# Sums of the last feature tile moved straight to their places, and three token tiles projected ahead in place of five

### What is the reference?

```python
q = (x @ Wq.T + bq).reshape(b, l, h, hd).transpose(0, 2, 1, 3)   # k and v likewise
scores = jnp.einsum('bhqd,bhkd->bhqk', q, k) / math.sqrt(hd)
scores = jnp.where(causal, scores, -jnp.inf)
att = jax.nn.softmax(scores, axis=-1)
out = jnp.einsum('bhqk,bhkd->bhqd', att, v)
out = out.transpose(0, 2, 1, 3).reshape(b, l, d)
attn = out @ Wo.T + bo
x = _layernorm(x + attn)
# linear layer
amax = jnp.max(jnp.abs(x2), axis=-1, keepdims=True)
x_scale = jnp.maximum(amax, 1e-08) / QMAX
x_q = jnp.clip(jnp.round(x2 / x_scale), -128.0, QMAX).astype(jnp.int8)
acc = lax.dot_general(x_q, weight_q, ...)            # int32
ffn = acc * x_scale * weight_scale[None, :] + bias
x = _layernorm(x + ffn)
```

### Which lines change?

For the last feature tile alone, `move_last` moves the 16 equal rows of each sum straight to `outsum`, with the values: six transfers for a group in place of two, in four groups. `move_sums`, `send` and `spread` of this tile are gone. `scaled_last` waits for the twelve transfers of one sequence, takes the reciprocal of all 128 x 512 elements in place, and then multiplies. TensorE projects three token tiles ahead (0, 1, 2) in place of five; token tiles 3 and 4 are projected through all four feature tiles after the last `attn_r`.

```diff
@@ -180,6 +180,7 @@
         pool_step = sem("pool_step")
         recips_out, recips_in = sem("recips_out"), [[sem(f"recips_in{m}_{b}") for b in range(B)] for m in range(KC)]
         apart = {"PE": sem("pe_apart"), "Pool": sem("pool_apart")}
+        last_in, last_recip = [sem(f"last_in{b}") for b in range(B)], sem("last_recip")
         recip_done, attn_f_done, attn_hi_done, attn_done = (
             sem("recip_done"), sem("attn_f_done"), sem("attn_hi_done"), sem("attn_done"))
         wo_loaded, late_loaded = sem("wo_loaded"), sem("late_loaded")
@@ -268,6 +269,18 @@
                     sp.dma_start(outsum[32 * r:32 * r + 32, m, 0, b * L:(b + 1) * L],
                                  pv_sb[p:p + GH * HD, r, :]).then_inc(out_moved[r], 16)
 
+            def move_last(n, r):
+
+                sp.wait_ge(pv_copied, n + 1)
+                for b in range(B):
+                    p, c = 2 * GH * HD * b, slice(b * L, (b + 1) * L)
+                    for hh in range(GH):
+                        at_sum = p + 3 * HD * hh
+                        sp.dma_start(outsum[32 * r + HD * hh:32 * r + HD * (hh + 1), KC - 1, 1, c],
+                                     pv_sb[at_sum:at_sum + HD, r, :]).then_inc(last_in[b], 16)
+                    sp.dma_start(outsum[32 * r:32 * r + 32, KC - 1, 0, c],
+                                 pv_sb[p + HD:p + HD + GH * HD, r, :]).then_inc(last_in[b], 16)
+
             def move_sums(m):
 
                 for hh, p in ((0, 0), (1, 3 * HD)):
@@ -329,7 +342,7 @@
                     send(0, 2)
                 if r == 2:
                     spread(0, 2)
-            move_out(NG - 4, 0, KC - 1)
+            move_last(NG - 4, 0)
             send(2, 3)
             set_rows(NG - 1, 3)
             spread(2, 3)
@@ -337,15 +350,11 @@
             sp.wait_ge(staged[3], 64 * KC)
             sp.dma_start(wf_words[:, :, :], WfT.rearrange("(k p) n -> p k n", p=P)).then_inc(late_loaded, 16)
             sp.dma_start(bo_all[:, :], bo.partition_broadcast(P)).then_inc(late_loaded, 16)
-            move_out(NG - 3, 1, KC - 1)
+            move_last(NG - 3, 1)
             sp.wait_ge(v_copied, NG)
             sp.dma_start(xb[:, :, :], x.rearrange("(t p) n -> p t n", p=P)).then_inc(xb_loaded, 16)
-            move_out(NG - 2, 2, KC - 1)
-            sp.wait_ge(pv_copied, NG)
-            move_sums(KC - 1)
-            move_out(NG - 1, 3, KC - 1)
-            send(KC - 1, KC)
-            spread(KC - 1, KC)
+            move_last(NG - 2, 2)
+            move_last(NG - 1, 3)
             sp.dma_start(fb_all[:, :], fb.partition_broadcast(P)).then_inc(scale_loaded, 16)
             sp.dma_start(ws_all[:, :], ws.partition_broadcast(P)).then_inc(scale_loaded, 16)
             for t in range(T // P):
@@ -527,15 +536,16 @@
             pe.wait_ge(wo_done, KC)
             for m in range(KC - 1):
                 pe.wait_ge(attn_done, B * (m + 1))
-                for t in (0, 1, 3, 4, 2):
+                for t in range(3):
                     if m == 0 and t == 2:
                         pe.wait_ge(pv_copied, NG)
                     out_proj(t, m, m + 1)
             pe.wait_ge(attn_done, B * (KC - 1) + 1)
-            for t in range(4):
+            for t in range(3):
                 out_proj(t, KC - 1, KC)
+            out_proj(3, 0, KC)
             pe.wait_ge(attn_done, B * KC)
-            out_proj(4, KC - 1, KC)
+            out_proj(4, 0, KC)
             pe.wait_ge(wf_done, 1)
             for t in range(NT):
                 transposes(t)
@@ -746,6 +756,15 @@
                 for r in range(4):
                     dve.wait_ge(out_moved[r], 32 * (m + 1) + 16)
                 dve.wait_ge(recips_in[m][b], 16)
+                nc.vector.tensor_tensor(attn_f[:, m, 2, c], outsum[:, m, 0, c], outsum[:, m, 1, c],
+                                        ALU.mult).then_inc(attn_f_done, 1)
+
+            def scaled_last(b):
+
+                m, c = KC - 1, slice(b * L, (b + 1) * L)
+                dve.wait_ge(last_in[b], 3 * 16 * 4)
+                nc.vector.reciprocal(outsum[:, m, 1, c], outsum[:, m, 1, c]).then_inc(last_recip, 1)
+                dve.wait_ge(last_recip, b + 1)
                 nc.vector.tensor_tensor(attn_f[:, m, 2, c], outsum[:, m, 0, c], outsum[:, m, 1, c],
                                         ALU.mult).then_inc(attn_f_done, 1)
 
@@ -794,9 +813,8 @@
                 nc.vector.tensor_copy(pv_sb[:, n % 4, :], pv[:, :]).then_inc(pv_copied, 1)
             for b in range(B):
                 attn_lo(2, b)
-            reciprocals(KC - 1, KC)
             for b in range(B):
-                scaled(KC - 1, b)
+                scaled_last(b)
             for b in range(B):
                 attn_lo(KC - 1, b)
```

### Where does the old version spend its time?

How to read it: one execution, slowest core, us unless ns; L and a number is a source line. 1 busy time by engine, 2 the same in 40 slices (tenths; PEclk the granted TensorE clock), 3 DMA queues, 4 the chain that set the end, 5 groups by cost and what they waited for, 6 DMA issues and landing times.

```text
span 285.3 us, 5730 instructions
## 1 busy us (share of the span) xinstructions
PE 246.4 (86%) x1998; PEld 150.6 (53%) x2000; DVE 186.6 (65%) x284; ACT 157.8 (55%) x238; POOL 96.7 (34%) x187
## 2 busy tenths in 40 slices
PE   2999999989979999997999989899789946894651
PEld 1888888867746454454555544445234834662120
DVE  2456733326797677786778779667954248889983
ACT  5348754100026577766768767657589215576462
POOL 5000000300134244545244454424633771334641
PEclk9999999999975899999999999989859997599555
DMA  6665004480042465664577666665159140001022
GB/s 200 210 214 150 0 0 96 96 140 0 2 96 52 87 132 120 119 111 88 104 132 131 129 124 177 150 110 168 32 165 301 45 147 1 0 37 40 37 83 102
DMA packets 15746, 29.47 MB, mean 103 GB/s; under 512 B 3696, under 2 KB 4976, under 8 KB 15728
## 3 DMA queue, kind: packets, MB, share of 16 engines
q1 hardware_dynamic: 15728, 29.24, 43.2%
HBM read 11.80 MB, written 2.23 MB: 49 GB/s over the span
## 4 chain that ended last, share of the span: by engine, by line
PE 62%; DVE 15%; DMA 8%; SPq 6%; ACT 5%; issue 3%; POOL 1%; DVEq 0%; POOLq 0%
PE slot L372 16%; PE pv L453 14%; PE slot L437 10%; PE slot L412 8%; PE pv L372 5%; DVE z L869 3%; ACT probs L588 3%; PE mt L372 3%; PE slot L500 2%; DMA kr<-slots_k 2%; PE slot L420 2%; DMA outsum<-recips 2%; DVE y L860 2%; DVE negmax L736 2%; DMA qr<-negrows 2%
## 5 line engine op out<-in xcount | busy, mean ns | idle before, releaser
L736 DVE TENSOR_REDUCE negmax<-slot 128x2 f32<-128x1024 f32 (+2 forms) x96 | 97.4, 1044 | 31.2 <-PE slot L420 31.2
L588 ACT ACTIVATE probs<-slot 128x1024 f32<-128x1024 f32 (+1 forms) x96 | 84.3, 884 | 44.3 <-PE slot L437 44.0
L974 POOL TENSOR_SCALAR_AFFINE_SELECT probs<-probs 128x512 f32<-128x512 f32 x64 | 41.3, 646 | 71.0 <-ACT probs L588 71.0
L453 PE MATMUL pv<-probs,v_ring 128*32 128x128 f32 (+3 forms) x512 | 51.4, 479 | 1.5 <-ACT pv_sb L610 0.9
L437 PE MATMUL slot<-qr,kr 51*128 51x512 f32 (+3 forms) x256 | 48.3, 420 | 4.1 <-DMA qr<-negrows 2.7
L412 PE MATMUL slot<-kr,qr 48*128 48x512 f32 (+3 forms) x256 | 47.3, 391 | 2.5 <-DMA kr<-slots_k 0.9
L437 PEld LDWEIGHTS slot<-qr,kr 51*128 51x128 f32 x256 | 23.6, 202 | 39.9 <-DVE negmax L736 20.8
L412 PEld LDWEIGHTS slot<-kr,qr 48*128 48x128 f32 x256 | 25.7, 196 | 11.2 <-ACT probs L588 7.6
L420 PE MATMUL slot<-mask,picks 64*128 64x64 bf16 x512 | 31.0, 201 | 0.0
L372 PE MATMUL slot<-x_hi,w_hi 128*128 128x512 f32 x48 | 19.8, 413 | 5.5 <-DVE x_lo L697 5.5
L420 PEld LDWEIGHTS slot<-mask,picks 64*128 64x128 bf16 x512 | 15.7, 100 | 13.7 <-issue 9.0
(11 more groups left out here) (129 smaller groups left out, 367.6 us busy)
## 6 DMA issues: line engine op xcount, KB each, us to landing
qr<-slots_q SPq DMA_DIRECT2D x32, 192.0 KB, 4.2
kr<-slots_k SPq DMA_DIRECT2D x32, 192.0 KB, 4.5
raw<-in_xT SPq DMA_DIRECT2D x8, 256.0 KB, 4.0
outsum<-pv_sb SPq DMA_DIRECT2D x32, 64.0 KB, 3.9
outsum<-recips SPq DMA_DIRECT2D x8, 256.0 KB
xb<-in_x SPq DMA_DIRECT2D x1, 2048.0 KB, 10.2
out<-res SPq DMA_DIRECT2D x8, 256.0 KB, 2.0
raw<-in_WqT SPq DMA_DIRECT2D x4, 256.0 KB, 3.7
```

The lines of the kernel that those rows point to most:

```text
L453: mm = nc.tensor.matmul(pv[32 * q:32 * q + 32, j * P:L], v_ring[r2][:, b * KC + j, 32 * hh:32 * hh + 32], probs[r2][:, off + s * w:off + ( ...
L588: nc.scalar.activation(o, a, ACT.Exp, scale=HD ** -0.5).then_inc(exp_done, 1)
L736: nc.vector.tensor_reduce(o, a, AX.X, ALU.max, negate=True).then_inc(max_done, 1)
L974: nc.gpsimd.affine_select(out=v, in_=v, compare_op=ALU.is_ge, fill=0.0, base=0, pattern=[[0, S4], [1, P]], channel_multiplier=-1).then_inc ...
```

### How fast was the old version?

| | us |
|---|---|
| median of 3 runs | 292.8 (290.17 to 293.99) |
| the profiled execution, its own time | 287.08 |
| its span | 285.3 |
| PE busy | 246.4 (86%) |
| VectorE busy | 186.6 (65%) |
| ScalarE busy | 157.8 (55%) |
| GpSimd busy | 96.7 (34%) |

### Faster or slower?

Slower: a run takes 1.5% more time than it did.

| | before | after |
|---|---|---|
| median of 20 runs, us | 291.64 (284.80 to 297.36) | 292.43 (288.52 to 299.83) |
| ratio after to before | | 1.0153, 95% interval 1.0099 to 1.0207 |
| the profiled execution, span, us | 285.3 | 289.6 |

The ratio compares only the executions within 1.5% of the fastest of each kernel, the medians stand for all 20. By the ratio the kernel became slower by 1.5%, some 4.4 us (0.0153 x 290); by the means of all 20 it is 2.2 us (293.15 against 290.96). The spans of the two profiles differ by 4.3 us.

What follows compares the result with a forecast made beforehand. A serial chain of transfers and VectorE work was taken to bound the kernel where the change acts. Terms -0.2, +0.5, +0.3 and -1.9 gave about -1.3 us, so 291.5 us, between 288 and 296.5.

Steps and rivals of the forecast that it cites:

- the chain behind the last pv copy: From the last pv copy to the projection: transfers, wide reciprocals and multiplications replace the HBM trip; resumption 234.5 us against 234.71, -0.2.
- the first step of the sum: Last pv copy to resumed projection: the copy's end kept at 221.33 us, resumption at nearly the same time, -0.2 us.
- The six transfers of the third of the last four groups: SyncE's issue at 0.62 us each: 3.7 us for the third group, from about 218.1 to 221.8 us.
- The wide reciprocal: VectorE before the first split: 6.1 ns an element, about 3.3 us for 512, 6.6 us for both sequences.
- the 5.1 of the forecast: Landing of sequence 0's last sums: issue ends at 223.6 us, about 2 us to land, data there at 225.7.
- 8.8: VectorE from data at 225.7 us: reciprocals 6.6, multiplications 1.4, first split 0.6, to 234.3, with gaps 234.5.
- The part behind the resumption: TensorE after the projection resumes: 33 matmuls before the first transpose, +0.5; low-clock first tiles, +0.3; no second idle stretch, -1.9 us.
- The strongest way to slower: After resumption: clock 0.50 through all 33 matmuls, late residual load costing 1 us, about 298 us; slower by over 2% 0.14.

### Why was the prediction wrong?

The prediction was 291.5 us, about 1.3 us faster than before, as the chain behind the last pv copy was to stay as long as before and the part behind it to gain. Measured was a loss of 1.5% (ratio 1.0153, interval 1.0099 to 1.0207), so the direction was wrong.

- **Main cause.** The loss lies between the turn of the last group's maxima (the transpose of the row maxima, behind which SyncE moves them to the scores as rows) and the last pv copy. In the first pair of profiles this stretch took 20.3 us in place of 15.9, while the time from the copy to the resumption of the projection stayed (13.9 against 14.1). TensorE ran the same 118 matmuls in it and was busy for 18.8 us in place of 14.7, since the granted clock was 0.50 for some 20 us and not for 10; it was idle for 1.45 us in place of 1.27. Another execution with all the moves, and five token tiles ahead as before, gave the same (20.5 us, idle 1.64, clock 0.50). So the greater part of the loss goes with a lower clock in the last group. From the turn to the resumption it took 34.2, 34.5 and 34.4 us in three profiles with all the moves in the order of the change, and 30.0, 30.5 and 28.4 in three of the kernel before: 4.7 us by the means, about the 4.4 us of the ratio.
- **The lower clock comes with the change, its trigger is open.** The mean granted clock of whole executions was 0.873 with the change and 0.889 without, measured side by side (6 and 17 executions), and lower by 0.012 to 0.023 in each of the other altered kernels too. 0.01 of it goes with 2.1 us; at the same mean clock the change itself costs an estimated 0.4 us (-0.5 to 1.4). In the last group the mean was 0.68, 0.89 and 1.00 in three executions of before, and 0.51, 0.70 and 0.50 in three with all the moves. It was also 0.50 in a kernel with the rows and the 2 MB load put ahead of the added moves, where TensorE waited no more for the rows and ran the same instructions with the same gaps as before up to the point where the clock rose in one and not in the other. So late rows are not needed for it, and what else lowers it no run shows. The Trainium skill says in "TensorE: Matmul & The Clock Gate", section "What's actually happening", that the low clock is the default and that recent activity of TensorE releases it. By that rule a wait that empties TensorE invites the low clock; the trace agrees in so far as every fall in this stretch came behind some idle time of TensorE, but not in which execution came back first.
- **The smaller part is SyncE's queue.** The change puts 16 more moves of some 0.6 us each into SyncE's one issue queue, 12 of them while the last groups of heads are still at work (the six transfers of the old trip that fall away stood behind the last pv copy), and what matters more stands behind them. Four of them stand ahead of the maxima rows of the last group: the rows were issued 3.4 to 3.9 us behind the turn of those maxima in place of 0.6, and TensorE waited 1.2 to 2.9 us for them in place of 0 to 0.4. At a clock of 0.50 this cost only 0.6 to 0.8 us up to the last copy (20.3 and 20.5 against 19.7 with the rows early), as it mostly took the place of another wait; in an execution at 0.70 TensorE was idle for 1.9 us more. The 2 MB load of the residual input went out 3.6 us later, and the last moves behind it.
- **The step that failed** is the first step of the sum: it took the last pv copy as fixed at about 221 us and counted only what came behind it, so both the issue queue and the clock ahead of it stood at nothing. The six transfers of the third of the last four groups were costed, at 0.62 us each and rightly; the same six of the first were not followed to what stands behind them, the maxima rows. In the trace of before those rows were issued 0.62 us behind the turn, and SyncE's queue had 0.7 us of room there for 2.5 us of transfers, which then took 3.7. The low clock of this stretch was counted as unchanged. The last pv copy came 5.1 us later in the first pair of profiles, 4.35 of them behind the turn: 0.6 to 0.8 by the rows, the rest at the lower clock.
- **Late rows alone can cost time, shown.** With nothing changed in the kernel before but the rows issued 3 us later, behind two weight loads, the ratio was 1.0244 (1.0160 to 1.0328) and TensorE waited 5.5 us for them. With only four transfers of sums put ahead of them the stretch took 32.3 us, with a wait of 3.6 us; the ratio of that kernel, 1.0207, was too wide to decide. In the kernel with the change and the 2 MB load put ahead, the rows were as late and the stretch up to the last copy took the 15.9 us of before.
- **Mending the queue did not bring the time back.** With the rows first in the kernel with the change the last pv copy was early again (15.4 us behind the turn), but SyncE then issued for 17 us on end, the last sums landed 7.85 us behind their issue, after the 2 MB load, and the stretch took 36.1 us; the ratio, 1.019 (0.9995 to 1.0384), leaves open whether that kernel is slower. With the rows and the load both first both holds were gone and the stretch still took 32.4 us, at a clock of 0.50; the ratio was 1.0115 (1.0027 to 1.0202).
- **The chain behind the copy was right in its sum, partly by luck.** Forecast was a resumption at nearly the same distance; the distance was 13.9 and 15.9 us with the change and 14.1, 15.6 and 15.1 before. The wide reciprocal, extrapolated from 64 and 128 elements to 3.3 us, took 3.35 us, and both ran ahead of the first split as forecast. But the data landed 4.2 us behind the start of the last copy and not the 5.1 of the forecast, and VectorE then needed 9.7 us and not 8.8, as its first multiplication took 1.56 us in place of 0.7. And where the last copy came early, the moves still stood behind the load: 20.7 us. The wide reciprocals were never run without the added moves, so their own price is argued from this chain.
- **The part behind the resumption was right in mechanism, small in size.** Forecast were low-clock matmuls first, then the full clock and no second low stretch, worth -1.1 us in all. The clock did that (0.50 at 241 us, 1.00 from 243 to 266 us), and resumption to end took 49.9 us against 50.6, but two other profiles of before took 50.9 and 49.9. With five tiles ahead again in the changed kernel it was 50.4 and the ratio stayed at 1.0207 (1.0076 to 1.0339): TensorE's order is not the cause.
- **Rivals.** The strongest way to slower was named as a low clock after the resumption and a residual load that holds up the last moves by 1 us. The clock was low ahead of it instead, in the last group; the late load was a real hold where the last group ran fast.

### What carries over to other kernels?

When transfers are added to an engine's issue queue, follow that queue forward to the next transfer that another engine waits for, and subtract the added issue time (here 0.6 us each) from the room ahead of it; the trace of before showed 0.7 us of room where 2.5 us were added. Here the replacement gained nothing by itself (13.9 us from the copy to the projection against 14.1), so nothing stood against what the change cost ahead of the copy. A hold that is taken away can show a second one in the same queue, so undoing one part of a change doesn't measure that part. Before a loss is put down to a wait, split the stretch into TensorE's idle and busy time: here idle time grew by 0.2 us and busy time, for the same matmuls, by 4.2. And compare the granted clock over many executions, as one profile can show either clock.

### What did the runs show of the hardware?

- The time from the end of the issue to the landing of a small move (16 or 32 rows of 2 KB) was 1.98 us when the 2 MB load ahead of it on the same queue had landed or was about to, and 3.95, 4.54 and 7.85 us when it had not. The load itself took 10.2 to 12.7 us from its issue.
- VectorE's reciprocal was close to linear in the elements of a partition: 552 ns for 64, 940 ns for 128 and 3,346 ns for 512, 6.1 ns an element from 64 to 128 and 6.3 from 128 to 512.
- The same program (the kernel before) had a mean granted clock of 0.68, 0.89 and 1.00 over the same group of heads in three executions, and the group took 15.9, 14.9 and 13.3 us.
